# Layer 0 of a four-layer residual stack from f32 products to three f16 passes of 64x64 quadrants

**Profile.** The page is one execution under the profiler, slowest core; times in us unless marked ns, Lnnn a source line. Parts: engine busy times, 40 slices in busy tenths (PEclk is TensorE's granted clock), DMA queues, the critical chain, the costliest instruction groups (busy, mean ns, idle before and its releaser), DMA issues.

```text
span 1290.1 us, 22713 instructions
## 1 busy us (share of the span) xinstructions
PE 1226.3 (95%) x6741; PEld 588.1 (46%) x6742; DVE 690.0 (53%) x1685; ACT 537.2 (42%) x613; POOL 44.8 (3%) x71
## 2 busy tenths in 40 slices
PE   3779999999999999999998999999999999999987
PEld 1334444544444444444444444444444444444443
DVE  5864466345546435654664547345455437355452
ACT  4772465125344126534655254225253234262521
POOL 0100000000000000000000000000000000000000
PEclk9879999999999999999999999999999999999999
DMA  7602563437353346635655462355363363563611
GB/s 278 234 1 60 177 197 79 82 73 206 70 182 75 75 107 179 196 70 182 192 135 141 82 189 62 76 150 129 73 205 73 58 196 67 120 174 66 195 34 34
DMA packets 216071, 160.38 MB, mean 124 GB/s; under 512 B 198032, under 2 KB 198160, under 8 KB 206832
## 3 DMA queue, kind: packets, MB, share of 16 engines
q1 hardware_dynamic: 207408, 97.17, 33.9%
q10 hardware_dynamic: 8640, 62.92, 12.7%
HBM read 95.57 MB, written 16.78 MB: 87 GB/s over the span
## 4 chain that ended last, share of the span: by engine, by line
PE 81%; DMA 3%; DVE 3%; ACTq 3%; ACT 2%; issue 2%; DVEq 0%; SPq 0%
PE psY L1248 43%; PE psZ L1379 22%; PE psY L1263 4%; PE psZ L1385 3%; PE psZ L1196 3%; DMA x2T<-parts 3%; PE psS L1231 3%; PE psS L1239 2%; ACTq L555 1%; DVE w L789 1%; ACT parts L496 1%; ACT w L459 1%; ACTq L530 1%; DVE parts L861 1%; ACT x2T L503 0%
## 5 line engine op out<-in xcount | busy, mean ns | idle before, releaser
L1248 PE MATMUL psY<-w,x1T 128*128 128x512 f16 x1584 | 353.4, 382 | 0.6 <-DVE w L789 0.6
L1248 PE MATMUL psY<-w,x3T 128*128 128x512 f16 x1488 | 331.5, 380 | 4.4 <-DVE xs L876 4.4
L1379 PE MATMUL psZ<-w,x2T 128*128 128x512 f16 x1296 | 294.9, 381 | 6.7 <-DMA x2T<-parts 6.7
L1248 PEld LDWEIGHTS psY<-w,x1T 128*128 128x128 f16 x1584 | 152.5, 99 | 178.0 <-issue 5.2
L1248 PEld LDWEIGHTS psY<-w,x3T 128*128 128x128 f16 x1488 | 143.3, 98 | 186.9 <-DVE xs L876 15.8
L1379 PEld LDWEIGHTS psZ<-w,x2T 128*128 128x128 f16 x1296 | 122.7, 98 | 151.4 <-issue 10.6
L861 DVE SCALAR_TENSOR_TENSOR parts<-xs,scale,parts 128x1024 f16<-128x1024 f32 x96 | 123.3, 1284 | 102.8 <-ACT parts L496 102.8
L789 DVE SCALAR_TENSOR_TENSOR w<-raw,wscale,w 128x2048 f32 (+1 forms) x64 | 148.0, 2352 | 41.0 <-ACT w L452 41.0
L452 ACT ACTIVATE w<-raw,wscale 128x2048 f32 (+1 forms) x64 | 124.7, 1994 | 63.3 <-DVE wscale L704 52.6
L496 ACT ACTIVATE parts<-xs,scale 128x1024 f16<-128x1024 f32 x96 | 110.2, 1148 | 64.9 <-DVE scale L828 55.7
L503 ACT ACTIVATE x3T<-xs 128x1024 bf16<-128x1024 f32 x30 | 31.7, 1057 | 245.3 <-DVE xs L889 245.3
(11 more groups left out here) (185 smaller groups left out, 791.9 us busy)
## 6 DMA issues: line engine op xcount, KB each, us to landing
raw<-in_W ACTq DMA_DIRECT2D x60, 1024.0 KB, 7.6
xs<-in_x SPq DMA_DIRECT2D x64, 256.0 KB, 3.5
out<-xs SPq DMA_DIRECT2D x64, 256.0 KB, 3.0
w<-in_W SPq DMA_DIRECT2D x8, 1024.0 KB, 8.8
raw<-in_W SPq DMA_DIRECT2D x4, 1024.0 KB, 11.5
w<-in_W SPq DMA_DIRECT2D x64, 16.0 KB, 2.1
w<-in_A SPq DMA_DIRECT2D x1, 640.0 KB, 4.3
w<-in_A SPq DMA_DIRECT2D x1, 544.0 KB, 11.6
```

Source lines behind the costliest of these rows:

```text
L1248: nc.tensor.matmul(psY[:, n * BANK:n * BANK + BANK], xt[:, xp, k, :], w[:, wp, k * D + n * BANK:k * D + n * BANK + BANK], start=(k == 0 an ...
L1379: last = nc.tensor.matmul(psZ[:, cols], xT[1][:, xp, k, :], weights2(v, wp, k, n), start=start, stop=stop)
```

**Old kernel.**

| | before |
|---|---|
| median of 3 runs | 1290.32 us (1289.86 to 1290.89) |
| profiled execution: time, span | 1291.85 us, 1290.1 us |
| TensorE busy | 1226.3 us, 95% |
| VectorE, ScalarE, GpSimd busy | 690.0 us (53%), 537.2 us (42%), 44.8 us (3%) |
| layer 0's products (L1196) | 128 records, 63.6 us busy |
| layer 2's products on 64 columns (L1385) | 384 records, 43.7 us busy, 380 ns each |
| GpSimd's copy of 128 x 512 f16 (L432) | 64 records, 695 ns each |
| from issue to landing: x half tile 256 KB, W0 16 KB, transposition of x2 | 3.5 us, 2.1 us, 4.4 us |
| issues of the 1 MB quarters of W2 (15 adapters) | 60 |
| chain that ended last | TensorE 81%, DMA 3%, VectorE 3% |

**Computes.**

```python
x = x + einsum('bct,bcd->bdt', x, W0[adapter])             # layer 0: mixes the 64 rows of a batch
x = x + x @ W1.T + (x @ A1[label]) @ B1.T * 0.5            # layer 1: 1024 x 1024, low rank 32
x = x + x @ W2[adapter].T                                  # layer 2: one of 16 weights of 1024 x 1024
x = x + x @ W3.T + 2 * sum_e gate_e * (x @ A3_e) @ B3_e    # layer 3: 8 experts, top 2 of (x @ Wr.T + bias)
```

**Change tried.** Layer 0 of tiles 2 to 31 becomes twelve f16 products of 64 x 64 by 512 columns: three passes, two column halves, two halves of the tile. For this the last 512 columns of x are loaded once more into `xsw` with the two batches exchanged, and W0 of both batches is loaded into both halves of the partitions. VectorE reduces the absolute maxima of x and W0 (`layer0_bound`), which go through the same transposition and broadcast as the adapter's maximum; `layer0_scale` turns them into scales, and GpSimd scales and splits both operands (`layer0_parts`) and multiplies the first half of x back. The loads of tile t+2 are issued in step t, between the transpositions of x2 and x1; before, the loads of tile t+1 stood at the start of step t. Tiles 0 and 1 keep the f32 products. Some small tiles share memory with others now.

```diff
+        w0h = sb("w0h", [P, 2, 2, C], F16)
+        xh = sb("xh", [P, 2, D], F16)
+        xsw = sb("xsw", [P, BANK], F32)
...
-            def load_x(u, batch_of):
-
+            half = [slice(h * C, h * C + C) for h in range(2)]
+
+            def tile_loads(u, halves_of_w0=1):
+
+                batches = [sp.value_load(batch[0:1, bass.ds(2 * u + h, 1)], min_val=0, max_val=B - 1) for h in range(2)]
+                adapters = [sp.value_load(w0id[0:1, bass.ds(2 * u + h, 1)], min_val=0, max_val=NA - 1) for h in range(2)]
                 if not (isinstance(u, int) and u == 0):
                     sp.wait_ge(x_ready[0], u)
-                for h in range(2):
-                    b = batch_of(h)
-                    rows = slice(h * C, h * C + C)
-                    sp.dma_start(xin[rows, :], x[bass.ds(b, 1)].rearrange("b c d -> (b c) d")
+                for h, b in enumerate(batches):
+                    sp.dma_start(xin[half[h], :], x[bass.ds(b, 1)].rearrange("b c d -> (b c) d")
                                  ).then_inc(x_loaded, 16)
-
-            def load_w0(u, adapter_of):
-                for h in range(2):
-                    rows = slice(h * C, h * C + C)
-                    sp.dma_start(w0[rows, rows], W0[bass.ds(adapter_of(h), 1)].rearrange("a c d -> (a c) d")
-                                 ).then_inc(w0_loaded, 16)
-
-            def tile_loads(u):
-                load_x(u, lambda h: sp.value_load(batch[0:1, bass.ds(2 * u + h, 1)], min_val=0, max_val=B - 1))
-                load_w0(u, lambda h: sp.value_load(w0id[0:1, bass.ds(2 * u + h, 1)], min_val=0, max_val=W2.shape[0] - 1))
+                for h, a in enumerate(adapters):
+                    for r in ([h], [0, 1])[halves_of_w0 - 1]:
+                        sp.dma_start(w0[half[r], half[h]], W0[bass.ds(a, 1)].rearrange("a c d -> (a c) d")
+                                     ).then_inc(w0_loaded, 16)
+                if halves_of_w0 == 2:
+
+                    for h, b in enumerate(batches):
+                        sp.dma_start(xsw[half[1 - h], :], x[bass.ds(b, 1)].rearrange("b c d -> (b c) d")[:, BANK:D]
+                                     ).then_inc(x_loaded, 16)
...
             load_w3()
-            tile_loads(2)
+            tile_loads(2, 2)
             transpose_parts(1, 1)
+            tile_loads(3, 2)
             transpose_parts(0, 2)
             store(0)
-            with sp.Fori(2, NT - 1) as t:
-                tile_loads(t + 1)
+            with sp.Fori(2, NT - 2) as t:
                 transpose_parts(2, t - 1)
                 transpose_parts(1, t)
+                tile_loads(t + 2, 2)
                 transpose_parts(0, t + 1)
                 store(t - 1)
+            transpose_parts(2, NT - 3)
+            transpose_parts(1, NT - 2)
+            transpose_parts(0, NT - 1)
+            store(NT - 3)
             transpose_parts(2, NT - 2)
...
+            def layer0_parts(u):
+
+                sx, sw = l0scale[:, 0:1], l0scale[:, 1:2]
+                xl, w0l = xin[:, 0:BANK], w0[:, :].rearrange("p (h d) -> p h d", h=2)
+                pool.wait_ge(l0_scale_ready, u - 1)
+                nc.gpsimd.tensor_tensor(w0[:, :], w0[:, :], sw.to_broadcast([P, P]), ALU.mult)
+                nc.gpsimd.tensor_scalar(xsw[:, :], xsw[:, :], sx, None, ALU.mult)
+                nc.gpsimd.tensor_scalar(xl, xl, sx, None, ALU.mult)
+                pool.drain()
+
+                scaled = ((w0l, w0h[:, HI], w0h[:, LO]),
+                          (xsw[:, :], xh[:, HI, BANK:D], xh[:, LO, BANK:D]),
+                          (xl, xh[:, HI, 0:BANK], xh[:, LO, 0:BANK]))
+                for src, hi, lo in scaled:
+                    nc.gpsimd.tensor_copy(hi, src)
+                pool.drain()
+                for src, hi, lo in scaled:
+                    nc.gpsimd.tensor_tensor(lo, src, hi, ALU.subtract).then_inc(l0_parts_ready, 1)
+                pool.drain()
+                nc.gpsimd.tensor_scalar(xl, xl, l0inv[:, 0:1], None, ALU.mult).then_inc(l0_parts_ready, 1)
+
+            def second_maximum(u):
+                second, prior, _ = new_adapter(pool, u, 1)
+                with pool.If(second > 0):
+                    over_partitions(at_adapter(prior))
+
             pool.wait_ge(batch_ready, 3)
             pool.wait_ge(fixed_hi, 1)
             pool.wait_ge(fixed_lo, 1)
             labels_of(0)
             labels_of(1)
-            with pool.Fori(2, NT) as t:
+            layer0_parts(2)
+            with pool.Fori(2, NT - 1) as t:
                 labels_of(t)
-                second, prior, _ = new_adapter(pool, t, 1)
-                with pool.If(second > 0):
-                    over_partitions(at_adapter(prior))
+                layer0_parts(t + 1)
+                second_maximum(t)
+            labels_of(NT - 1)
...
             def next_scale(t, n, prior, slot):
 
                 with dve.If(n > 0):
-                    weight_max(at_adapter(prior), 0, wmax16[:, :])
+                    weight_max(at_adapter(prior), 0, wmax16[:, 0:1])
                 dve.drain().then_inc(tmax_ready, 1)
-                dve.wait_ge(trow_done, t)
-                nc.vector.tensor_reduce(wrow16[:, :], psU[0:1, ROW_AT:ROW_AT + P], X, ALU.max).then_inc(trowmax_ready, 1)
+                maxima_of_row(t)
                 with dve.If(n > 0):
-                    dve.wait_ge(tcast_done, t)
+                    dve.wait_ge(tcast_done, t + 1)
                     dve.sem_inc(wall_ready, 1)
                     weight_scale_of(at_adapter(prior), psU[:, CAST_AT:CAST_AT + 1], slot + SLOT)
+                layer0_scale(t)
+                with dve.If(n > 0):
                     adapter_low(prior, slot, [0])
+
+            def maxima_of_row(t):
+
+                dve.wait_ge(trow_done, t + 1)
+                nc.vector.tensor_reduce(wrow3[:, :], psU[0:MAXIMA, ROW_AT:ROW_AT + P], X, ALU.max).then_inc(trow_reduced, 1)
+                dve.wait_ge(trow_reduced, t + 1)
+                nc.vector.tensor_scalar(wdiag16[:, :], ident[0:MAXIMA, 0:MAXIMA], wrow3[:, 0:1], None, ALU.mult
+                                        ).then_inc(trowmax_ready, 1)
+
+            LINKS0 = 3
+
+            def layer0_bound(u):
+
+                dve.wait_ge(x_loaded, u * 64)
+                dve.wait_ge(w0_loaded, u * 64)
+                nc.vector.tensor_reduce(wmax16[:, 1:2], xin, X, ALU.max, apply_absolute_value=True)
+                nc.vector.tensor_reduce(wmax16[:, 2:3], w0[:, :], X, ALU.max, apply_absolute_value=True)
+
+            def layer0_scale(t):
+
+                base = t * LINKS0
+                dve.wait_ge(tcast_done, t + 1)
+                scale_from(psU[:, CAST_AT + 1:CAST_AT + 3], l0expo[:, :], l0flip[:, :], l0_chain, base)
+                nc.vector.tensor_scalar(l0inv[:, :], l0expo[:, :], 2.0 ** TOP / SCALE_MAX, 2.0 ** -TOP,
+                                        ALU.max, ALU.mult).then_inc(l0_chain, 1)
+                nc.vector.tensor_scalar(l0scale[:, :], l0flip[:, :], 2.0 ** (TOP - 1), SCALE_MAX,
+                                        ALU.mult, ALU.min).then_inc(l0_scale_ready, 1)
+                dve.wait_ge(l0_chain, base + 3)
+                nc.vector.tensor_tensor(l0unscale[:, :], l0inv[:, 0:1], l0inv[:, 1:2], ALU.mult)
...
             def add_x1(u):
                 dve.wait_ge(l0_done, u + 1)
-                nc.vector.tensor_tensor(x1, psZ[:, :], xin, ALU.add).then_inc(x_ready[0], 1)
+                if isinstance(u, int) and u < 2:
+                    nc.vector.tensor_tensor(x1, psZ[:, :], xin, ALU.add).then_inc(x_ready[0], 1)
+                else:
+                    nc.vector.scalar_tensor_tensor(out=x1, in0=psZ[:, :], scalar=l0unscale[:, 0:1], in1=xin,
+                                                   op0=ALU.mult, op1=ALU.add).then_inc(x_ready[0], 1)
...
-            def tile_step(t):
+            def tile_step(t, x_follows=True):
                 x2_and_gates(t)
                 add_x1(t + 1)
                 n, prior, slot = new_adapter(dve, t + 1, 0)
                 row_unscale(1, t)
                 row_scale(0, t + 1)
+                if x_follows:
+                    layer0_bound(t + 2)
                 split_low(0, t + 1)
                 make_out(t - 1)
                 next_scale(t, n, prior, slot)
...
-            def layer0(u, tiles_before):
+            def layer0(u):
+
+                for i, (xp, wp) in enumerate(PASSES):
+                    for n in range(HALVES):
+                        for h in range(2):
+                            k = h ^ n
+                            contracted, rows = slice(k * C, k * C + C), slice(h * C, h * C + C)
+                            cols = slice(n * BANK, n * BANK + BANK)
+                            last = nc.tensor.matmul(psZ[rows, cols], w0h[contracted, wp, h, :], xh[contracted, xp, cols],
+                                                    start=(i == 0), stop=(i == 2))
+                last.then_inc(l0_done, 1)
...
```

(99 more changed lines are left out.)

**Predicted.** TensorE, busy 95% of the span, was taken to bound the kernel. Its stalls, 9.6 us in some 12 tiles and 5.3 us in 16, gave 115 + 85 = 200 us; shaded a little, the forecast was 1480 us, range 1420 to 1530.

**After the run.** Run time went up by 21.5%.

| | before | after |
|---|---|---|
| median | 1290.61 us | 1569.15 us (1565.3 to 1569.89) |
| ratio after / before | | 1.2149 (95% interval 1.2132 to 1.2167) |
| span of the profiled execution | 1290.1 us | 1568.1 us |
| TensorE busy, idle (span less busy) | 1226.3, 63.8 us | 1280.1, 288.0 us |
| VectorE, GpSimd busy | 690.0, 44.8 us | 776.7, 390.5 us |

The kernel became 21% slower. Of the 278.0 us of span, 224.2 are TensorE's idle time and 53.8 its busy time, although layer 0 itself shrank. These are groups of the changed kernel's page: line, engine, operation, count, then busy time (us) and mean duration (ns), then idle time before them (us) and what ended it.

What follows compares the result with a forecast made beforehand.

Steps and rivals of the forecast that it cites:

- The direction: Whole kernel: slower by over 0.2% at 91%, within 0.2% at 2%, faster by over 0.2% at 7%.
- the main cause: Layer 2: VectorE, waiting in order for the new loads, releases the maxima product late, so TensorE stands; 200 us in all.
- the sum: Stalls of some 12 tiles of the first kind and 16 of the second, 115 + 85 = 200 us, shaded a little.
- The size of the stall: At the maxima product: 9.6 us in a tile with an adapter load, about 5.3 us without.
- the gap for the register loads: SyncE, after the x2 transposition's issue: register loads at 0.8 us a pair, so 1.7 us.
- the issues of x: SyncE, after the register loads: x takes 1.9 us.
- those of W0: SyncE, after x: four W0 loads take 3.5 us.
- those of the exchanged halves: SyncE, after W0: two exchanged halves of x take about 1.9 us, then about 3 us to land.
- A shorter layer 0 brings nothing: Layer 0: quadrant products save 0.6 to 1.2 us in 30 tiles, but TensorE only reaches the same wait sooner.
- GpSimd hides: GpSimd's splits, some 8 us by its 0.7 us for a 512-column copy, hide behind the next layer 1.

**Why the prediction was wrong.**

The forecast was 1480 us (1420 to 1530) and slower; the kernel took 1569.15 us. The direction and the main cause held; the time was missed since the sum ended with TensorE's stall and left out what follows it: the slow clock above all, and smaller waits.

- **Main cause, right.** The forecast was that VectorE, which works in order, would hold up TensorE, as the change puts a wait for loads of the next tile but one ahead of work that TensorE needs at once. So it was: TensorE stood 188.9 us ahead of the small product that transposes the column of maxima inside layer 2, and VectorE stood 263.0 us for the last of the loads. With that wait and VectorE's two reductions of x and W0 left out (GpSimd waited for the loads itself) the kernel took 1352.17 us. With the reductions kept but reading data that was there already, it took 1350.2 us. So about 217 of the 278.5 us hang on the wait, and none that shows on the reductions.
- **The size of the stall, nearly right.** 9.6 us was forecast for a tile with an adapter load and 5.3 us for others, 200 us in all. Measured were 8.3 to 8.8 us in 12 steps, 2.1 us in the first, 0.2 in the last and 4.1 to 6.9 us in the others, 188.9 us in all. Inside, errors cancelled in part. In a step with an adapter load the gap for the register loads took 2.8 us instead of 1.7; the issues of x took 1.25 us instead of 1.9, those of W0 2.42 instead of 3.5, those of the exchanged halves 1.12 instead of 1.9; and VectorE went on 2.3 us after the last issue, where 3 were reckoned.
- **The step that failed: the sum ended with the stall.** While TensorE stood, its granted clock fell from 1.00 to 0.50 (2.4 to 1.2 GHz), and it stayed there for some 4 us of the work that followed. Layer 2's products took 398.1 us instead of 338.6, 59.5 us that the forecast did not have. With 28 more products put into the wait, the six products behind a fully covered wait took 1.47 us instead of 2.74, and the kernel got faster in spite of the extra work (1553.75 us against 1569.15). With VectorE's wait left out, layer 2's products took the 338.6 us of before.
- **Small waits, left out.** TensorE waited 30.7 us for x2 ahead of layer 3 (4.4 before) and once 10.9 us for GpSimd's parts of tile 2. The stall of 188.9, the clock's 59.5, these 26.3 and 10.9 and the 13.8 us by which layer 3's products grew, mostly in the slow clock behind the wait for x2, come to 299.4 us. Less the 32.1 us of layer 0 that is 267 of the 278.0 us of span; 11 us were not traced.
- **A shorter layer 0 brings nothing: right, but not by the way that was forecast.** Twelve quadrant products take 0.84 us a tile where the f32 ones took 1.93. With the old products put back the kernel took 1567.73 us, the same. The forecast was that TensorE would only reach the stall sooner, but the stall is as long either way (188.4 and 188.9 us). The gain was lost right behind layer 0 instead: with the old products the wait for x2 was 17.7 us instead of 30.7, and layer 3's products took 330.7 us instead of 345.3. That is 27.6 of the 33.9 us by which layer 0 grew. The Trainium skill, page "TensorEngine Tiling (Array Packing)", section Overview, has the array work as four independent 64x64 tiles. The trace agrees: each product lasts 0.376 us, and twelve of them, four at a time, end after 0.84 us, where two at a time would take 1.4 (an estimate from the 0.23 us in which layer 2's products follow each other).
- **GpSimd hides, half right.** The forecast was that its scaling and splitting of x and W0, some 8 us a tile, hides behind the next layer 1. It took some 10 us a tile, and TensorE waited for it only once. But it slowed VectorE beside it: its splits of the adapter's weights took 2.59 us instead of 2.35, and three of them stand right ahead of x2. In the kernel that has constants for the bounds and took 1352.17 us, leaving out GpSimd's work brought them back to 2.35 us, the wait for x2 from 36.2 to 28.7 us and the time to 1332.09 us. The Trainium skill, page "SBUF — State Buffer", section "SBUF: two separate sides", says that the two engines share one port pair as an exclusive lock, among others when a VectorE instruction has both inputs in SBUF and GpSimd reads SBUF. VectorE's splits read two tensors in SBUF, and the trace agrees in that they were slower beside GpSimd and not without it; whether the lock is the reason, no run here shows.

Even without VectorE's wait for the loads the change loses 62 us. 20 us of it went with GpSimd's work. The longer row of issues ahead of the store is likely another part: without that wait, VectorE waited ahead of x3, layer 2's output, 17 times (59.0 us) for the store to leave its buffer, 20 times (76.9 us) when GpSimd's work was left out too, and once (1.0 us) when the extra loads were issued after the store. How much of the time it is worth stays open, because with the loads after the store GpSimd became late (76.6 us of waits, 1372.77 us). Nor was it tried to move the loads to another engine's queue, or to tell the extra loads from the later place of all loads: in one step with an adapter load, x itself landed some 3 us before VectorE went on (an estimate from its issue and the 3.7 us from issue to landing on the changed kernel's page), so the extra loads would be some 3 us of that stall of 8.7 us.

**What to carry to other kernels.**

A wait inside an in-order engine costs everything behind it in that order, so before putting one in, look for the next thing there that the bottleneck engine needs, and how far away it is: here 1.5 us of added reductions a tile were free and the wait in front of them cost 217 us in all. When TensorE stalls for several microseconds, add to the sum what the work after the stall loses at half clock: 59.5 us behind 188.9 us of stalls here. A saving on the bottleneck engine can be worth nothing when the next thing it needs is made by another engine: of 34 us of layer 0 here, 28 came back as a wait for x2 and slower products right behind it.

**What the runs showed of the hardware.**

- The clock outlasts its cause. In the changed kernel six products of layer 2 behind the maxima product took 1.47 us after a wait of 2.07 us, and 2.74 us after waits of 4.11 us and more. After waits of 2.4 to 3.4 us, in the run with 28 products put into the wait, both occurred, and with the f32 products put back they took 1.94 and 2.07 us after two waits of 4.18 and 4.28 us. Even shorter waits can do it: of the waits for x2, one of 1.91 us left the next 30 products at 8.34 us and one of 2.38 us at 6.65 us.
- Small VectorE casts lose most beside GpSimd. The cast of 128 x 32 in layer 1's low part took 183 ns on average before and 523 ns in the changed kernel, at worst 1178 ns. With constants for the bounds it took 633 ns, and with GpSimd's work left out as well 189 ns.
- Between the end of the x2 transposition's issue and the first load's issue, where SyncE has only four register loads to do and a semaphore that is there or 0.1 us away, 2.8 us passed in a step with an adapter load and 3.5 us in one without, more than the four W0 issues behind them took (2.42 us).
